# Paged attention with three small layers: the seam between rounds, the weight splits and the mix rows placed anew

### What is the reference?

```python
# layer 0
q, k, v = x @ Wq.T, x @ Wk.T, x @ Wv.T            # 32 / 8 / 8 heads of 128
q, k = rope(rmsnorm(q), pos), rope(rmsnorm(k), pos)
kc, vc = k_cache[block_table], v_cache[block_table]   # 16 pages of 32 keys a row
scores = q @ concat(kc, k).T / sqrt(128)
scores = where(valid, scores, -1e30)
o = softmax(scores) @ concat(vc, v)
x = x + o.reshape(32, 32, 4096) @ Wo.T
# layers 1 to 3
x = x + einsum('bct,bcd->bdt', x, weights[condition])      # 32 x 32 a row: the "mix"
W = weight + einsum('i,ijk->jk', scale * wscale, wq) + dot(scale, wzp)
x = x + x @ W.T + b
x = x + (x @ B[adapter_ids].T) @ A[adapter_ids].T
```

### Which lines change?

- The turned new keys go to the PSUM bank `WO` of the output projection rather than to `MA`, which the turned queries use; TensorE's order in the seam changes with it.
- The first scores of a round, their masking and their exponential are issued in the round before, ahead of the turning of the last outputs. That turning now stands behind the next round's first projection.
- Splits of weights stand two by two in other steps, and two splits of the output weights in the seam; the loads of the weights move.
- The mix rows are gathered ahead of the last round's values and made into matrices one step later.

```diff
-W_AT = ({2: (0,), 3: (1,), 7: (2,), 8: (3,)}, {2: (4, 5)})
+W_AT = ({1: (0, 1), 3: (2, 3)}, {1: (4, 5)})
-WO_AT = {2: (0,), 3: (1,), 7: (2,), 8: (3,)}
+SEAM = PAIRS + 2
+WO_AT = {2: (0, 1), SEAM: (2, 3)}
...
             # GpSimd
-            gather(ROUNDS)
             po.wait_ge(s["wo_lo_done"], WO_PARTS * HALVES * GROUPS)
             for i in range(TILES):
                 po.indirect_dma_start(out=mix_all[:, i, :], out_offset=None, in_=t["mix"],
...
+            gather(ROUNDS)
...
             # ScalarE, round_
-                    if i < PAIRS:
...
+                    if 1 <= i < PAIRS:
+                        exponentials(n, i)
...
                 if not last:
                     take_queries(n + 1)
                     take_new_keys(n + 1)
-                take_outputs(n, 1)
+                    exponentials(n + 1, 0)
+                for piece in output_weights.get(SEAM, ()):
+                    act.wait_ge(s["wo_parts"], new * (16 * WO_PARTS) + 16 * (piece // HALVES + 1))
+                    split_output_weights(piece)
                 if not last:
                     load_values(n + 1)
+                take_outputs(n, 1)
...
             # VectorE, round_
-                    if i == 3 and last:
+                    if i == 4 and last:
                         prepare_mixes()
-                    if i == 4 and last:
+                    if i == 5 and last:
                         prepare_bias()
                 if not last:
                     take_queries(n + 1)
+                    masked(n + 1, 0)
                 outputs(n, 1)
+                for piece in output_weights.get(SEAM, ()):
+                    v.wait_ge(s["wo_hi_done"], new * (WO_PARTS * HALVES) + (piece + 1))
+                    split_output_weights(piece)
                 low_outputs(n, 1)
...
             # TensorE
-            def new_keys(n):
-                pe.wait_ge(s["qt_sb_a"], n + 1)
+            def new_keys(n, first=False):
+                if not first:
+                    pe.wait_ge(s["acc_done"], n - 1)
                 for h in range(GH):
-                    ins = nc.tensor.transpose(bank(MA)[:, P * h:P * (h + 1)], qrope[:, QH + h, :], ident[:])
+                    ins = nc.tensor.transpose(bank(WO)[:, P * h:P * (h + 1)], qrope[:, QH + h, :], ident[:])
...
                     if 1 <= i < PAIRS:
                         transpose_probs(n, i - 1)
-                    if i >= 2:
-                        values(n, i - 2)
                     if i == PAIRS:
-
                         transpose_probs(n, PAIRS - 1)
                         if not last:
                             queries(n + 1)
+                            new_keys(n + 1, first)
+                    if i == PAIRS + 1 and not last:
+                        scores(n + 1, 0)
+                    if i >= 2:
+                        values(n, i - 2)
                     if i == 1 and not first:
                         output_projection(n - 1)
                     if i in (0, 2, 3) and not last:
                         project(n + 1, max(0, i - 1))
+                    if i == 0 and not first:
+                        outputs(n - 1, 1)
                     if i == 6:
                         if not last:
                             pe.wait_ge(s["raw_v"], n + 2)
                         outputs(n, 0)
-                if not last:
-                    new_keys(n + 1)
-                    scores(n + 1, 0)
-                outputs(n, 1, last)
+                if last:
+                    outputs(n, 1, True)
```

More of the change, by code:

```diff
@@ L238, in load_rope, with load_round @@
                 sp.dma_start(rope[:].rearrange("p f d -> p (f d)"), t["ropes"][:, bass.ds(i * (4 * D), 4 * D)]).then_inc(s["rope_in"], 16)
-            def load_round(m, i, kg, ki, store=True, load=True, early=(), late=()):
+            def load_round(m, i, kg, ki, store=True, load=True, early=(), middle=(), late=()):
                 load_tokens(m, i)
@@ L254, in load_round @@
                 load_rope(m, i)
+                for load_part, g, part in middle:
+                    load_part(g, part)
                 for b in range(2, SP_B) if kg is not None else ():
@@ L325, in _, with load_group @@
             load_round(2, 2, 0, 1, store=False, load=False, early=((load_output_weights, 0, 1),))
-            with sp.Fori(3, TILES) as i:
+            with sp.Fori(3, TILES - 1) as i:
                 load_round(i, i, 0, i - 1)
-            with sp.Fori(1, GROUPS) as g:
-                load_weights(g, 0)
-                load_round(g * TILES, 0, g - 1, TILES - 1, early=((load_weights, g, 1),), late=((load_weights, g, 2),))
+            load_round(TILES - 1, TILES - 1, 0, TILES - 2, late=((load_weights, 1, 0),))
+            def load_group(g, last=False):
+                load_round(g * TILES, 0, g - 1, TILES - 1, early=((load_weights, g, 1),), middle=((load_weights, g, 2),))
                 load_round(g * TILES + 1, 1, g, 0, early=((load_output_weights, g, 0),))
                 load_round(g * TILES + 2, 2, g, 1, early=((load_output_weights, g, 1),))
-                with sp.Fori(3, TILES) as i:
+                with sp.Fori(3, TILES - 1) as i:
                     load_round(g * TILES + i, i, g, i - 1)
+                load_round(g * TILES + (TILES - 1), TILES - 1, g, TILES - 2, late=() if last else ((load_weights, g + 1, 0),))
+            with sp.Fori(1, GROUPS - 1) as g:
+                load_group(g)
+            load_group(GROUPS - 1, True)
             store_stream(ROUNDS - 3, ROUNDS - 3)
@@ L491, in take_new_keys @@
                 act.wait_ge(s["kn_psum"], n + 1)
-                nc.scalar.copy(kT_new[:].rearrange("p h k -> p (h k)"), bank(MA, GH * P)).then_inc(s["kn_sb"], 1)
+                nc.scalar.copy(kT_new[:].rearrange("p h k -> p (h k)"), bank(WO, GH * P)).then_inc(s["kn_sb"], 1)
             take_proj(0, True)
@@ L522, in load_keys, with exponentials @@
                               ).then_inc(s[f"kt_in{BT - 1}"], 16)
+            def exponentials(n, i):
+                act.wait_ge(s["s_done"], n * PAIRS + (i + 1))
+                act.wait_ge(s["pt_psum"], n * PAIRS + (i - 1 if i >= 2 else 0))
+                nc.scalar.activation(probs[:, i % 2, 0:KEYS], sc[:, i % 2, :], ACT.Exp, bias=bias[:, i % 2:i % 2 + 1],
+                                     scale=-1.0, accum_out=sums[:, i:i + 1]).then_inc(s["p_sb"], 1)
             def round_(n, kg=None, ki=None, last=False, ahead=True, new=None, weights={}, output_weights={}):
@@ L574, in take_outputs @@
                                bank(MB).rearrange("p (b h s) -> p b h s", b=nb, h=QH)).then_inc(s["ot_hi"], 1)
+            exponentials(0, 0)
             round_(0, new=0, output_weights=WO_AT)
@@ L757, in add_output, with masked @@
                 nc.vector.tensor_tensor(acc[:], bank(WO), acc[:], ALU.add).then_inc(s["acc_done"], 1)
+            def masked(n, i):
+                if i % GH == 0:
+                    v.wait_ge(s["mask_done"], n * BT + (i // GH + 1))
+                v.wait_ge(s["p_sb"], n * PAIRS + (i - 1 if i >= 2 else 0))
+                v.wait_ge(s["s_psum"], n * PAIRS + (i + 1))
+                v.sem_inc(s["vector_waits"], 1)
+                nc.vector.tensor_tensor_reduce(out=sc[:, i % 2, :], in0=psum[:, 512 * SC:512 * SC + KEYS],
+                                               in1=mask[:, i // GH % 2, :], scale=-SCALE, scalar=3e38,
+                                               op0=ALU.add, op1=ALU.min,
+                                               accum_out=bias[:, i % 2:i % 2 + 1]).then_inc(s["s_done"], 1)
             def round_(n, last=False, first=False, ahead=True, new=None, weights={}, output_weights={}):
                 for i in range(PAIRS + 2):
-                    if i < PAIRS:
-                        if i % GH == 0:
-                            v.wait_ge(s["mask_done"], n * BT + (i // GH + 1))
-                        if i >= 2:
[L766 to L774, removed]
+                    if 1 <= i < PAIRS:
+                        masked(n, i)
                     if i >= 2 and i % GH == 0:
@@ L876, in prepare_bias @@
                 nc.vector.tensor_copy(wb, bcol[0:B, 3:4].to_broadcast([B, P])).then_inc(s["wdone"], 1)
+            masked(0, 0)
             round_(0, new=0, output_weights=WO_AT, first=True)
@@ L917, in _, with project @@
             mm = nc.tensor.matmul
-            def project(m, part):
+            def project(m, part, first=False):
                 pe.wait_ge(s["w_lo_done"], m // TILES * (3 * HALVES) + (part + 1) * HALVES)
@@ L923, in project @@
                     pe.wait_ge(s["x_lo_done"], m + 1)
+                    if not first:
+                        pe.wait_ge(s["qt_sb_a"], m)
                 elif part == 2:
@@ L944, in queries @@
                 ins.then_inc(s["qt_psum"], 1)
-            def new_keys(n):
-                pe.wait_ge(s["qt_sb_a"], n + 1)
+            def new_keys(n, first=False):
+                if not first:
```

(7 more changed lines are left out.)

### What did one profiled run look like?

One profiled execution on the slowest core, in us unless ns is written; L12 is line 12 of the kernel. 1 busy time (PEld: TensorE's weight loads), 2 busy tenths in 40 slices (PEclk: granted clock), 3 DMA queues, 4 the chain that ended last, 5 costly groups with the idle time before them and its releaser, 6 DMA issues.

```text
span 1414.8 us, 31419 instructions
## 1 busy us (share of the span) xinstructions
PE 1303.8 (92%) x7602; PEld 1044.2 (74%) x7602; DVE 784.8 (55%) x1522; ACT 640.9 (45%) x1723; POOL 685.0 (48%) x721
## 2 busy tenths in 40 slices
PE   2599999999989999999999999999999999999698
PEld 1378787777768777777877777777877777777564
DVE  7565555556665555556665555556665555555322
ACT  2344544445454444445564444445554444444211
POOL 4374554455544545555443555554445455554300
PEclk9699999999999999999999999999999999999899
DMA  7766656678665656676765666566866666555311
GB/s 231 215 192 172 160 166 165 165 199 204 193 181 145 166 160 174 173 185 197 201 179 151 162 175 170 152 181 191 219 189 168 162 175 170 153 141 154 116 38 60
DMA packets 361485, 238.69 MB, mean 169 GB/s; under 512 B 309761, under 2 KB 314497, under 8 KB 356002
## 3 DMA queue, kind: packets, MB, share of 16 engines
q1 hardware_dynamic: 259202, 150.39, 37.2%
q0 software_dynamic: 24832, 67.27, 17.1%
q10 hardware_dynamic: 77376, 20.36, 6.7%
HBM read 221.05 MB, written 14.68 MB: 167 GB/s over the span
## 4 chain that ended last, share of the span: by engine, by line
PE 75%; issue 7%; ACTq 5%; DVE 4%; SPq 3%; ACT 2%; POOL 2%; DMA 1%; DVEq 0%; POOLq 0%
PE psum L977 19%; PE psum L992 13%; PE psum L962 9%; PE psum L1031 4%; PE psum L1032 4%; PE psum L1033 4%; PE psum L928 4%; PE psum L929 4%; PE psum L930 4%; ACTq L518 4%; PE psum L994 2%; PE psum L1076 2%; PE psum L1043 2%; SPq L225 2%; POOL vv_sb L410 1%
## 5 line engine op out<-in xcount | busy, mean ns | idle before, releaser
L410 POOL DMA_INDIRECT vv_sb<-v,rows_now_sb x512 | 565.6, 1105 | 228.3 <-issue 123.7
L771 DVE CUSTOM_DVE_ANT_0 sc_sb<-psum,mask_sb 128x544 f32<-128x544 f32 x256 | 184.8, 722 | 339.0 <-PE psum L994 303.3
L992 PE MATMUL psum<-kT_sb,qT_sb 128*128 128x512 f32 x512 | 268.7, 607 | 50.6 <-DVE bias_sb L771 26.6
L531 ACT COPY pT_sb<-psum 128x640 f32<-128x640 f32 x256 | 176.7, 690 | 288.0 <-PE psum L962 171.5
L977 PE MATMUL psum<-vv_sb,pT_sb 128*128 128x128 f32 x2048 | 280.0, 280 | 7.8 <-DMA vv_sb<-v,rows_now_sb 6.6
L977 PEld LDWEIGHTS psum<-vv_sb,pT_sb 128*128 128x128 f32 x2048 | 249.9, 193 | 19.9 <-ACT pT_sb L531 7.3
L537 ACT ACTIVATE probs_sb<-sc_sb,bias_sb 128x544 f32<-128x544 f32 x256 | 192.6, 752 | 121.2 <-DVE bias_sb L771 110.1
L962 PE MATMUL psum<-ident_sb,probs_sb 128*128 128x128 f32 x1280 | 191.6, 281 | 8.4 <-ACT probs_sb L537 8.2
L380 POOL TENSOR_SCALAR varr_sb<-ssq_sb 128x10 f32<-128x10 f32 x32 | 7.1, 223 | 379.6 <-ACT qrope_sb L481 379.6
L994 PEld LDWEIGHTS psum<-kT_new_sb,qT_sb 128*128 128x128 f32 x512 | 98.2, 192 | 124.1 <-issue 124.1
L928 PE MATMUL psum<-w_hi_sb,x_hi_sb 128*128 128x512 f32 x384 | 161.6, 421 | 26.8 <-POOL w_lo_sb L395 18.9
(11 more groups left out here) (116 smaller groups left out, 1705.9 us busy)
## 6 DMA issues: line engine op xcount, KB each, us to landing
kT_sb<-kT SPq DMA_DIRECT2D x1552, 32.0 KB
wq_in_sb<-wq SPq DMA_DIRECT2D x32, 1024.0 KB, 7.0
kT_sb<-kT ACTq DMA_DIRECT2D x496, 32.0 KB
stage_sb<-wqkv SPq DMA_DIRECT2D x10, 1024.0 KB, 6.1
x_in_sb<-xT SPq DMA_DIRECT2D x32, 256.0 KB
stage_sb<-wo SPq DMA_DIRECT2D x8, 1024.0 KB, 5.2
vv_sb<-v,rows_now_sb POOLq DMA_INDIRECT x512
acc_sb<-stream SPq DMA_DIRECT2D x32, 256.0 KB, 2.6
```

Of the source, the lines that this page charges most:

```text
L410: po.indirect_dma_start(out=vv[:, b, c, :], out_offset=None, in_=t["v"], in_offset=bass.IndirectOffsetOnAxis(ap=rows_now[:, b, c:c + 1], a ...
L531: nc.scalar.copy(pT[:, j % 2, :], psum[:, 512 * PT:512 * PT + PCOLS]).then_inc(s["pt_sb"], 1)
L771: nc.vector.tensor_tensor_reduce(out=sc[:, i % 2, :], in0=psum[:, 512 * SC:512 * SC + KEYS], in1=mask[:, i // GH % 2, :], scale=-SCALE, sc ...
L992: mm(bank(SC).rearrange("p (j k) -> p j k", j=NPP), qT[:, h, b, :], kT[:, b, :, PSIZE * h:PSIZE * (h + 1)], start=True, stop=True)
```

### What were the times without the change?

| what | us |
|---|---|
| median of 3 runs | 1415.41 (1414.95 to 1418.87) |
| the profiled execution's own time | 1416.6 |
| its span in the profile | 1414.8 |
| TensorE busy | 1303.8 (92%) |
| VectorE busy | 784.8 (55%) |
| ScalarE busy | 640.9 (45%) |
| GpSimd busy | 685.0 (48%) |

### What did the forecast say?

TensorE, busy 92% of the span, was taken as the bound, so only its waits could be won. Seam 21 us, last round 8 us and new-weight rounds 4 us summed to 33 us: 1382 us, range 1366 to 1402 us.

### Did it help?

New time over old: 0.990, so faster.

The kernel after takes 1402.7 us (median of 4 runs, 1400.6 to 1403.23) against 1416.17 us before (1414.95 to 1418.87): 13.5 us less, a ratio of 0.990 with a 95% interval of 0.9881 to 0.9918. The forecast was 1382 us with a range of 1366 to 1402 us, 33 us less than before; the kernel became faster, but by less.

The account below looks back on a forecast made before the run.

Parts of the forecast that it names:

- the new seam between rounds: Between rounds: waits for new keys and queries go, some time is given back to the probabilities; about 21 us gained.
- the mix rows: Last round: gathered first, they come some 10 us sooner and shorten the 10.0 us mask wait; net about 8 us.
- Two splits now stand together in a short step, so I count only 4 us.: Rounds taking in new weights: of 16.6 us of mask waits, mostly there, only 4 us were counted as gain.
- The mechanism of the seam: Between rounds: evictions run under matmuls, removing the key wait; about 0.6 us returns waiting for probabilities; net 0.55 us in 26 rounds.
- the five seams that were to give 1.35 us each: The few seams where the next scores wait for the queries, nearer 2 us each; net gain 1.35 us in five.
- the late values: Last round: with mix rows gathered first, the last values come 10 us later and may cost 2 to 3 us.
- The way to the slower side: Seams: 0.6 us for probabilities plus 1 us for outputs each round, late values eating the mix-row gain; 1425 us, slower chance 0.05.

### Why was the prediction wrong?

The kernel after is 13.5 us faster, where 33 us were forecast. The main cause: the change moved the splits of the second pair of weight pieces to step 3 of the round, where they held TensorE for some 9 us in each of three rounds. With that pair alone put back to the steps 7 and 8 the kernel took 1375.6 us, 27 us less than with the whole change.

By the traces of parts, its span of 1398.8 us is 16.0 us shorter, from three terms: the new seam between rounds alone shortens the stretch from the first to the last turning of the queries by 11.9 us (1247.2 to 1235.3 us), the mix rows the end by 12.0 us (119.3 to 107.3 us), and the new places of the weight loads and splits lengthen the former stretch again by 7.8 us (1235.3 to 1243.1 us). The forecast had 21 and 8 us for the first two, and 4 us of gain for the third.

**The step that failed: "Two splits now stand together in a short step, so I count only 4 us."** It still counted a gain, and did not ask when the load for the pair at step 3 lands, nor what stands behind the pair in VectorE's order. That load can only be issued when the first pair has left the buffer, and was issued still behind the store of the stream and a load of 1 MB, wq. In the first of the three rounds ScalarE waited 5.7 us for it, VectorE 9.4 us for ScalarE, and TensorE 9.0 us for the mask that comes later in VectorE's order; the three rounds rose from 40.7 to some 50 us each, 27.7 us in all. With the pair put back they took 38.8 us each. Of this loss 13 to 15 us hang on the late load: with the load put ahead of the store and of wq the kernel took 1387.7 us, with the pair split at step 5 1389.4 us. The rest is the splits standing ahead of work that TensorE waits for: with the sooner load and only one of the two left at step 3 it still took 1383.3 us. That two splits stand together was not the harm by itself: the first pair, together at step 1, cost nothing that is seen once the second was put back.

**The same term was too low for the other splits.** With the pair put back, the stretch from the first to the last turning of the queries took 1215.3 us, 20.0 us less than with the seam alone: so much the other moved splits and loads gained, where 4 us were counted. The pair at step 3 took 27.8 us from it.

**The price of the wait was higher than the wait.** After 9 us without a matmul TensorE was granted 0.50, and 0.61 in the next 4.5 us. The Trainium skill, "TensorE: Matmul & The Clock Gate", Part 1, says that the default state is throttled and that activity releases the throttle; the trace agrees, with 0.50 (1.2 GHz) at the end of the wait and 1.00 (2.4 GHz) in the stretch behind those 4.5 us. Likewise the load: with wq, another 1 MB, issued 0.7 us ahead of it, it landed in 8.6 us, and with the order of the two turned in at most 6.1 us. The Trainium skill, "DMA: Bandwidth & Descriptors", section "Issuing engines are not separate DMA queues", says that DMAs started by ScalarE, SyncE or GpSimd run on the same 16 DMA engines and interleave there, whichever of the three started them; in the trace these engines were busy for 0.96 of the 8.6 us in which both loads and keys were under way. Whether it matters who starts a load it does not show, since both came from SyncE's queue.

**The mechanism of the seam was right, and one of its sizes was off.** The forecast let the waits for the new keys go and gave back 0.6 us a round to a wait for the probabilities, 0.55 us net. The waits for the new keys fell from 16.7 to 0.5 us, the new wait for the probabilities measured 0.74 us at nearly every seam, and a plain round fell from 39.3 to 38.8 us. That this came so close to 0.55 us is in part luck: the wait given back was longer than forecast, and a gain that was not counted made up for it, for with the first exponential moved up the old waits for a round's first probabilities, 8.2 us in all, went too. Mis-sized were the five seams that were to give 1.35 us each, because they waited for the queries (the trace has six such seams): they stand in the rounds with splits, and with the seam changed alone, splits in their old places, that wait was still there, 10.3 us against 7.4 us before. It went only with the splits moved: the nine rounds that follow the three with that pair took 372.0 us before, 369.0 us with the seam alone, 357.0 us with the pair put back and 351.3 us in the kernel after.

**The mix rows were right, and mis-sized the other way.** The longest wait, 10.0 us, went; the late values cost one wait of 2.1 us, within the 2 to 3 us forecast. The end gained 12.0 us and not 8, and the mix rows changed alone shortened it by 11.5 us, for a ratio of 0.9923; there the late values cost only 0.2 us. Part of the difference is the clock again: in the kernel before, the step right behind the 10.0 us took 4.85 us, at a granted clock of 0.56, where the next took 2.70 us.

**The way to the slower side** that the forecast named, another 1 us a round for outputs turned late, did not come: the output projection waits for them 2.3 us in all. What made the kernel slower than forecast was not among the ways named.

### What carries over to other kernels?

When work is moved to an earlier step on an in-order engine, two times must be read from the trace before its own duration: when its input lands, and which instruction behind it on that engine TensorE waits for next. A pair of splits that took ScalarE 2.0 us and VectorE 2.4 us held TensorE for 9 us, because a load, ScalarE and VectorE stood in line ahead of a mask. And a gain ahead of a wait for something else is lost at that wait: the seam alone made the last round wait 11.2 us in place of 10.0 us for the mix rows. What the seam and the mix rows are worth together, without the moved splits, no run shows.

### What did the hardware show that was not expected?

- A wait of TensorE cost more than its length: 9.0 us of waiting were followed by a step of 4.51 us in place of 2.70 us, at a granted clock of 0.61.
- A load of 1 MB landed in 6.0 us (median of nine in the kernel before), and in 8.5 to 9.6 us in the three places of the kernel after where another of 1 MB was issued 0.5 to 0.7 us ahead of it.
